# Attention scores in pairs of heads from both halves of TensorE's rows

### What is the reference?

```python
xn = _layernorm(x)
sim = jnp.einsum('bhid,bhjd->bhij', q, k)          # 16 heads, 8 channels each
sim = sim + jnp.transpose(bias, (2, 0, 1)) * SCALE + causal
attn = jax.nn.softmax(sim, axis=-1)
out = jnp.einsum('bhij,bhjd->bhid', attn, v)
...
gate, up = jnp.split(jnp.einsum('nd,ejd->nej', xn, gate_up_proj) + gate_up_proj_bias, 2, axis=-1)
gate, up = jnp.minimum(gate, 7.0), jnp.clip(up, -7.0, 7.0)
act = (up + 1.0) * gate * jax.nn.sigmoid(1.702 * gate)
out = jnp.einsum('nei,edi->ned', act, down_proj) + down_proj_bias
y = jnp.einsum('ned,ne->nd', out, combine)         # combine: softmax of the 4 largest router logits
return x + attention(xn) + y
```

### What was edited?

`ROW_GROUPS` gives the order of the row groups in the second stage, so that units 0 and 1 of a group of four are of row groups 0 and 2, and units 2 and 3 of 1 and 3. In the first stage a pair takes row groups r and r + 2. `prob_scores` now takes a pair: it waits for both banks, and issues the first matmul of each head and then the second of each. In the first stage the matmuls of the two heads were in turn already.

```diff
+ROW_GROUPS = (0, 2, 1, 3)
...
-            return [(u, u // 16, u % 4, u % 16 // 4) for u in range(first, last)]
+            return [(u, u // 16, ROW_GROUPS[u % 4], u % 16 // 4) for u in range(first, last)]
...
-            return [(j, j // 8, 2 * (j % 2), j % 8 // 2) for j in range(first, first + counts[i])]
+            return [(j, j // 8, j % 2, j % 8 // 2) for j in range(first, first + counts[i])]
...
-                        rows = slice(32 * (r + i), 32 * (r + i) + 31)
+                        rows = slice(32 * (r + 2 * i), 32 * (r + 2 * i) + 31)
...
-            def prob_scores(u, b, r, g):
-                s = S[u % 2]
-                pr.fill(s)
-                rows = slice(32 * r, 32 * r + 32)
-                q, k = q_rows[rows, g, b * SEQ:(b + 1) * SEQ], k_rows[rows, g, (1 - b) * SEQ:(2 - b) * SEQ]
-                nc.tensor.matmul(s.ps[:, 0:SEQ], k[:, P:SEQ], q, start=True, stop=True)
-                nc.tensor.matmul(s.ps[:, SEQ:SEQ + P], k[:, 0:P], q[:, P:SEQ], start=False, stop=True,
-                                 skip_group_check=True).then_inc(s.full, 1)
+            def prob_scores(pair):
+                sides = []
+                for u, b, r, g in pair:
+                    s = S[u % 2]
+                    pr.fill(s)
+                    rows = slice(32 * r, 32 * r + 32)
+                    sides.append((s, q_rows[rows, g, b * SEQ:(b + 1) * SEQ], k_rows[rows, g, (1 - b) * SEQ:(2 - b) * SEQ]))
+                for s, q, k in sides:
+                    nc.tensor.matmul(s.ps[:, 0:SEQ], k[:, P:SEQ], q, start=True, stop=True)
+                for s, q, k in sides:
+                    nc.tensor.matmul(s.ps[:, SEQ:SEQ + P], k[:, 0:P], q[:, P:SEQ], start=False, stop=True,
+                                     skip_group_check=True).then_inc(s.full, 1)
...
-                    h, p = 4 * r + g, probs[:, (4 * grp + r) % P_SLOTS, :]
+                    h, p = 4 * r + g, probs[:, (4 * grp + ROW_GROUPS.index(r)) % P_SLOTS, :]
...
-                    for u in first:
-                        prob_scores(*u)
+                    prob_scores(first)
...
-                    for u in second:
-                        prob_scores(*u)
+                    prob_scores(second)
```

More of the change, by code:

```diff
@@ L637, in seed_bias @@
                     act.wait_ge(bias_whole, g + 1)
-                nc.scalar.copy(wide[w][:, :, 0:384], bias[:, h:h + 5:4, :]).then_inc(seeded[w], 1)
+                nc.scalar.copy(wide[w][:, :, 0:384], bias[:, h:h + 9:8, :]).then_inc(seeded[w], 1)
             def copy_x():
@@ L897, in reduce_max @@
                 dve.wait_ge(scored[w], scored_n[w].step())
-                nc.vector.tensor_reduce(row_max[:, 2 * b + 1, h:h + 5:4], wide[w][:, :, 0:SEQ], AX.X, ALU.max)
-                nc.vector.tensor_reduce(row_max[:, 2 * b, h:h + 5:4], wide[w][:, :, SEQ:SEQ + P], AX.X,
+                nc.vector.tensor_reduce(row_max[:, 2 * b + 1, h:h + 9:8], wide[w][:, :, 0:SEQ], AX.X, ALU.max)
+                nc.vector.tensor_reduce(row_max[:, 2 * b, h:h + 9:8], wide[w][:, :, SEQ:SEQ + P], AX.X,
                                         ALU.max).then_inc(reduced[w], 1)
```

### Where does the old version spend its time?

How to read it: one execution, slowest core, us unless ns; L and a number is a source line. 1 busy time by engine, 2 the same in 40 slices (tenths; PEclk the granted TensorE clock), 3 DMA queues, 4 the chain that set the end, 5 groups by cost and what they waited for, 6 DMA issues and landing times.

```text
span 639.5 us, 10123 instructions
## 1 busy us (share of the span) xinstructions
PE 597.5 (93%) x3596; PEld 355.2 (56%) x3596; DVE 497.3 (78%) x1050; ACT 459.9 (72%) x709; POOL 223.3 (35%) x189
## 2 busy tenths in 40 slices
PE   5889999899989999899998999989998999999996
PEld 3555556464655556655565655655565655656453
DVE  4799867997697875988769976898769887698742
ACT  3867668777776767786777876877767877777542
POOL 6764324442153411533225331444115331243100
PEclk9989999999997999999998999989999999989858
DMA  6840024100520006100061003400061000610000
GB/s 197 291 178 2 2 75 174 34 2 2 206 76 0 4 1 229 53 1 3 2 231 50 3 2 108 155 19 3 2 226 39 1 3 3 231 33 2 2 2 17
DMA packets 27379, 42.58 MB, mean 67 GB/s; under 512 B 2504, under 2 KB 17920, under 8 KB 25152
## 3 DMA queue, kind: packets, MB, share of 16 engines
q1 hardware_dynamic: 27040, 41.77, 19.2%
q10 hardware_dynamic: 288, 0.16, 0.1%
HBM read 26.82 MB, written 2.25 MB: 45 GB/s over the span
## 4 chain that ended last, share of the span: by engine, by line
PE 68%; DVE 17%; issue 7%; ACT 5%; DMA 1%; SPq 1%; POOL 0%; DVEq 0%; ACTq 0%; POOLq 0%
PE y L426 19%; PE values_misc L470 8%; PE scores L458 8%; DVE u_buf L888 5%; PE gate L368 4%; DVE row_max L898 3%; PE gate L370 3%; PE gate L369 3%; PE up L368 3%; PE values_misc L482 3%; DVE xn L821 3%; PE up L369 2%; PE up L370 2%; ACT s_buf L669 2%; PE scores L442 2%
## 5 line engine op out<-in xcount | busy, mean ns | idle before, releaser
L1083 POOL TENSOR_TENSOR aw_buf<-s_buf,comb_all 128x512 f32<-128x512 f32 x128 | 166.4, 1300 | 269.6 <-DVE s_buf L893 158.4
L907 DVE TENSOR_TENSOR probs<-scores,bias 128x384 f32<-128x384 f32 x256 | 133.9, 551 | 48.3 <-PE scores L459 46.0
L426 PE MATMUL y<-aw_buf,dn_t 128*128 128x512 f32 x256 | 144.6, 647 | 0.0
L693 ACT ACTIVATE probs<-probs 128x768 f32<-128x768 f32 x128 | 106.1, 846 | 48.5 <-DVE probs L907 47.1
L669 ACT ACTIVATE s_buf<-gate,gate_bias 128x512 f32<-128x512 f32 x128 | 87.7, 685 | 31.9 <-PE gate L370 30.2
L893 DVE SCALAR_TENSOR_TENSOR s_buf<-s_buf,u_buf 128x512 f32<-128x512 f32 x128 | 99.9, 780 | 4.3
L888 DVE TENSOR_SCALAR u_buf<-u_buf 128x512 f32<-128x512 f32 x128 | 79.6, 622 | 18.6 <-ACT u_buf L675 18.6
L675 ACT ACTIVATE u_buf<-up,up_bias 128x512 f32<-128x512 f32 x128 | 87.6, 684 | 0.9 <-PE up L370 0.3
L368 PE MATMUL gate<-xn_hi,gu_lo 128*128 128x512 f32 x128 | 81.3, 635 | 6.1 <-ACT s_buf L669 4.8
L458 PEld LDWEIGHTS scores<-q_rows,k_rows 32*128 32x128 f32 x256 | 33.4, 188 | 66.4 <-issue 34.8
L470 PE MATMUL values_misc<-probs,v_one 128*32 128x256 f32 (+1 forms) x1024 | 68.3, 352 | 0.0
(11 more groups left out here) (112 smaller groups left out, 857.8 us busy)
## 6 DMA issues: line engine op xcount, KB each, us to landing
comb_all<-comb_dram SPq DMA_DIRECT2D x16, 1024.0 KB, 6.3
q_rows<-qk_hi SPq DMA_DIRECT2D x16, 256.0 KB, 4.4
k_rows<-qk_hi SPq DMA_DIRECT2D x16, 256.0 KB, 4.3
x_in<-in_x SPq DMA_DIRECT2D x8, 256.0 KB, 3.2
probs<-in_gu_t SPq DMA_DIRECT2D x8, 256.0 KB, 6.2
bias<-dist_dram SPq DMA_DIRECT2D x4, 512.0 KB, 6.7
q_rows<-qk_lo SPq DMA_DIRECT2D x8, 256.0 KB, 4.5
k_rows<-qk_lo SPq DMA_DIRECT2D x8, 256.0 KB, 4.2
```

Source lines behind the costliest of these rows:

```text
L426: nc.tensor.matmul(Y.ps[:], dn_t[:, k, :], aw_buf[:, k % AW_SLOTS, :], start=False, stop=False).then_inc(slot_free, 1)
L693: nc.scalar.activation(p, p, ACT.Exp).then_inc(probs_ready, 1)
L907: nc.vector.tensor_tensor(probs[:, u % P_SLOTS, :], s.ps[:, 0:384], bias[:, h, :], ALU.add).then_inc(s.free, 1)
L1083: nc.gpsimd.tensor_tensor(aw_buf[:, k % AW_SLOTS, :], s_buf[:, k % SU_SLOTS, :], comb_all[:, k // 2, :], ALU.mult).then_inc(weighted, 1)
```

### What were the times without the change?

| | |
|---|---|
| median of 3 runs | 640.6 us (640.21 to 644.25) |
| profiled execution | 641.4 us, span 639.5 us |
| busy | PE 597.5 us (93%), PEld 355.2 (56%), DVE 497.3 (78%), ACT 459.9 (72%), POOL 223.3 (35%) |
| mean granted clock of TensorE | 0.954 of full |
| chain that ended last | PE 68%, DVE 17%, issue 7%, ACT 5% |
| L458, first matmul of a head, second stage | 64.4 us busy, 256 of 393 ns |
| L907, VectorE adds the bias | 133.9 us busy, 256 of 551 ns |

### Did it help?

Change in run time: +3.6%.

The changed kernel takes 661.25 us (median of 5 runs, 659.85 to 664.51) where the kernel before took 640.6 us (median of 5 runs, 634.71 to 644.25); the ratio is 1.0365, with a 95% interval of 1.0316 to 1.0413. It is slower by about 21 us, and outside the range that was predicted.

The account below looks back on a forecast made before the run. Little of TensorE's saving was taken to lie on the path, with VectorE setting the pace in places. Gains of 0.3 and 0.4 us a tile, 0.7 us times 8 tiles, gave 5.6 us and 635.0 us, range 628 to 641.

Parts of the forecast that it names:

- a pair over both halves would take 0.2 us instead of 0.39 us: Score matmuls, second stage: halves run side by side, so a spread pair takes about 0.2 us, 0.19 us less.
- a pair would cost 1.55 us: Second stage, where VectorE sets the pace: 0.48 plus 1.02 plus some 0.05 us of hand-over, against 1.44 us before.
- The early pairs lose about 0.1 us: Second stage: early pairs were expected to lose about 0.1 us each, within a net gain of about 0.3 us a tile.
- those behind long other matmuls gain up to 0.19 us: Second stage: pairs behind long other matmuls were to win up to 0.19 us, within about 0.3 us a tile net.
- the strongest way to slower: Wait for both banks costs 0.1 us at half of all 128 pairs, no gain elsewhere: 647 us; over 1% slower 0.09.
- The first stage gains 0.4 us a tile from pairs alone: Stage of the maxima: lone or late-seeded pairs save 0.19 us and first maxima start as much earlier, about 0.4 us a tile.

### Why was the prediction wrong?

The main cause of the slowdown is the wait for both banks ahead of the first head. With the new issuing on the old row groups the kernel took 658.94 us, with both waits but the heads' matmuls not in turn 657.19 us, and with the new row groups under the old issuing 640.81 us, against 640 us before and 661.25 us for the whole change. TensorE's waits for the bias adds ahead of its score matmuls come to 19.2, 18.6 and 19.0 us in the traces of the three kernels with both waits, and to 0.3 us in the two without.

- **The kernel before had a half of the rows working one matmul after another, so a pair over both halves would take 0.2 us instead of 0.39 us.** This step failed, and with it the whole gain. It was read from eight matmuls, four in either half, that took no longer than four; but four groups side by side give that as well as two halves do. The unit that the runs show is the row group of 32 rows: two heads in neighbouring groups, in groups 0 and 2, or four heads in all four groups all take 0.37 to 0.39 us, and only two heads in one and the same group take longer, 0.60 us. There was nothing to win. The trace of the kernel before held the contradiction, in the order of starts in a pair of the second stage, timeline of PE:

```profile
297.31 0.39 PE L458 MATMUL scores<-q_rows,k_rows 32*128 32x256 f32 x2
297.53 0.23 PE L459 MATMUL scores<-q_rows,k_rows 32*128 32x128 f32 x2
```

  The kernel before issues both matmuls of one head (L458, L459) and then both of the other. Yet the first matmuls of both heads (x2) start before the second of either, within 0.39 us together: the two neighbouring groups did not take turns. With both heads in one group the four matmuls start one by one.

  A fixed part hid this. An estimate of it: in one group the pair has 384 columns more in a row and takes 0.21 us more, and at the 0.23 us that 512 columns take in the gate matmuls 384 columns are 0.17 us; so of 0.39 us some 0.2 us do not depend on the columns. What this part consists of was not taken apart. It misled because 768 columns in a row at that rate are 0.35 us, so close to 0.39 us that the pair looked serial. The Trainium skill, "TensorEngine Tiling (Array Packing)", Tiling Modes and Key Properties, lists four tiles of 32 x 128 and says that different tiles can load weights and multiply in parallel; the traces agree, 0.39 us in two tiles and 0.60 us in one. The same list says that a change of tiling mode drains the engine; no run here shows whether that is the fixed part.

- **Where VectorE sets the pace, a pair would cost 1.55 us, 0.1 us more than before.** The mechanism was right and the size a little low. It is 1.62 us between pairs in the fourth tile, of which 0.45 us from scores to add, 1.03 us of adds and 0.14 us of hand-over, which had been put at 0.05 us.

- **The early pairs lose about 0.1 us, those behind long other matmuls gain up to 0.19 us, 0.3 us a tile to the good.** With no gain to set against the loss, the second stage of a middle tile went from 25.25 to 26.62 us. Times 8 tiles that 1.37 us makes 11 us, an estimate. It is what had been named as the strongest way to slower, a wait for both banks with no gain elsewhere; that had been put at 0.8 us a tile and 647 us.

- **The first stage gains 0.4 us a tile from pairs alone.** It gained nothing: a pair with no second pair beside it took 0.39 us after the change and 0.37 us before, and with the new row groups under the old issuing the stage took 26.7 us in a middle tile, as before.

- **Not in the sum: the clock.** Of the 20 us that the span grew, some 11 us are the second stage's own; in tiles two to seven, which ran it at full clock in both kernels, it grew by 1.2 to 1.4 us each. The remaining 9 us are a balance that goes with stretches of half clock (a granted clock of 0.5): about 2 us more in the first stage of each of tiles four to seven and some 4 us more around the end of the first tile, against 1.0 us less in the first stage of the third tile and 2.4 us less in that of the eighth, where such stretches became shorter or went. They are no direct work of the wait: the same longer stretches came in the kernel before when six matmuls were added to a tile, with no wait for both banks, and with the new issuing alone they came in two of those four tiles and not in the other two. That they belong to where the work lies in time is argued from the traces, not shown; the cause of this part stays open.

### What carries over to other kernels?

When two buffers pass between two engines, let each use wait for its own buffer only; one wait for both ahead of the first use closes the loop, and the next round then starts only after the consumer's last step: 1.62 us a round here, where 1.44 us had been seen. Before spreading work over another part of an engine, look in the trace at which instructions start together, and not only at how long a group takes: eight matmuls in the time of four fit two halves side by side as well as four groups. A change of one or two us a tile should be judged with the granted clock beside it, by stage, as the same work of a stage took 26.2 us at full clock and 28.8 us with 6.8 us at half clock.

### What did the hardware show that was not expected?

- Score matmuls of 32 rows run side by side in two row groups, neighbours as well as groups two apart, and with the two matmuls of a head issued one after the other: 0.37 to 0.39 us a pair in turn and not in turn, in neighbouring groups as in groups two apart, against 0.60 us in one group. In two groups they need not start in the order of issue: the kernel before issues both matmuls of one head and then both of the other, and the first ones of both started at 297.31 us, the second ones at 297.53 us.
- Adding 0.7 us of matmuls to seven tiles of the kernel before, behind the last score pair, left the time at 638.37 us, ratio 0.9992 (0.9952 to 1.0031). In its trace the first stage of tiles four to seven ran at full clock throughout and took 26.2 us instead of 26.7 to 26.8 us, and the last tile's second stage took 24.7 us instead of 28.5 us, with some 8 us of it at half clock instead of some 19 us.
